# Token tower on one core: later sine units moved behind the folded products, fewer warming matmuls, and a split, packed embedding product

### Which function is being tuned?

```python
def _L0_tok_ref(input_ids, ...):
    bits = (input_ids[..., None] & 2 ** jnp.arange(16) > 0).astype(jnp.float32)
    x = jnp.sin(30 * (jnp.einsum('blc,hc->blh', bits * 2 - 1, w1) + b1))
    x = jnp.sin(30 * (jnp.einsum('blh,oh->blo', x, w2) + b2))
    x = jnp.sin(30 * (jnp.einsum('blh,oh->blo', x, w3) + b3))
    out = (jnp.einsum('blh,eh->ble', x, wo) + bo) * impulse_scale
    return out * (jnp.sum(bits, axis=-1, keepdims=True) > 0)

def _L0_attn_ref(x, ...):
    xn = _rmsnorm(x, rms_mix_w)
    g, v, d = xn @ Wg.T + bg, xn @ Wv.T + bv, xn @ Wd.T + bd
    x = x + _scan_causal(sigmoid(g) * tanh(v), 0.001 + 0.998 * sigmoid(d))
    xn = _rmsnorm(x, rms_ffn_w)
    return x + (silu(xn @ W_gate.T) * (xn @ W_up.T)) @ W_out.T

def _L0_ffn_ref(x, ...):
    h = float2fix(x @ w1 + b1, 8)
    h = float2fix(pwlin_gelu_basic(h, 8, 8), 8)
    return float2fix(h @ w2 + b2, 8)

h = _L0_tok_ref(x, ...)
h = h + _L0_attn_ref(_layernorm(h), ...)
h = h + _L0_ffn_ref(_layernorm(h), ...)
```

### What was edited?

- Units 5 to 7 are now worked behind the folded products of iteration 0, and units 8 to 11 behind those of iteration 1; none is left between the gate/up products. The order of the twelve units, their banks and the place of their range reductions change with it.
- `keep_warm` calls: seven of 7, 2, 2, 2, 4, 8, 6 matmuls become four of 9, 1, 1, 3.
- For chunks 1 to 7 the embedding is two fp32r matmuls of 128 rows for each 128 tokens, from hi and lo parts of sines and weights; ScalarE makes the hi parts (two more copies a chunk), VectorE the lo part (one more subtraction). Chunk 0 keeps the plain product.
- In the prologue the bits of a chunk pair are taken one pair at a time between other VectorE work, and the folded weights are split half by half. The w2 hi and lo parts are made between the gate/up products of iteration 1. Some staging buffers move.

```diff
-WARM = (7, 2, 2, 2, 4, 8, 6)
-UNITS = (0, 0), (0, 1), (1, 0), (2, 0), (0, 2), (0, 3), (1, 1), (1, 2), (1, 3), (2, 1), (2, 2), (2, 3)
-EARLY = 6
+WARM = (9, 1, 1, 3)
+UNITS = (0, 0), (0, 1), (1, 0), (2, 0), (0, 2), (1, 1), (1, 2), (0, 3), (1, 3), (2, 1), (2, 2), (2, 3)
+EARLY, MID = 5, 8
...
# TensorE
             def embed(c, first):
                 wait(pe, x3_rdy, c, 1)
+                if first:
+                    wait(pe, x3_lo, c, 0)
                 for t in range(NT):
-                    mm = pe.matmul(rowb[t // 2][:, t % 2 * D:(t % 2 + 1) * D], x3[0:HB, first % 2, t * P:(t + 1) * P],
-                                   wemb[0:HB, :], start=True, stop=True)
+                    dst, tok = rowb[t // 2][:, t % 2 * D:(t % 2 + 1) * D], slice(t * P, (t + 1) * P)
+                    if first:
+                        pe.matmul(dst, x3_main[:, tok], we_main[:], start=True, stop=False)
+                        mm = pe.matmul(dst, x3_rest[:, tok], we_rest[:], start=False, stop=True)
+                    else:
+                        mm = pe.matmul(dst, x3[0:HB, 0, tok], wemb[0:HB, :], start=True, stop=True)
...
                         sine_product(0)
                         sine_product(1)
-                        keep_warm(trb[1], WARM[5])
                         sine_product(2)
                         pe.wait_ge(loads["small"], NSMALL)
                         pe.wait_ge(s_const, 9)
                         fold_transpose()
-                        keep_warm(trb[1], WARM[6])
-                        for n in range(3, EARLY):
-                            sine_product(n)
+                        sine_product(3)
+                        sine_product(4)
                         fold_weights(0)
...
                     if first == 1:
                         pe.wait_ge(s_whi, KD)
                         pe.wait_ge(s_wlo_v, 2 * KD)
+                        pe.wait_ge(s_tok_t, MID)
                     for f in range(FS):
                         gate_up(i, first, f)
-                        if first == 1:
-                            sine_product(EARLY + f)
...
+                if first == 0:
+                    for n in range(EARLY, MID):
+                        if n > EARLY:
+                            wait(pe, gvd_th, i, n - EARLY + 2)
+                        sine_product(n)
...
                 if first == 1:
+                    for n in range(MID, MID + 3):
+                        wait(pe, gvd_th, i, n - MID + 3)
+                        sine_product(n)
                     wait(pe, h3_rdy, i - 1, 2)
                     keep_warm(rowb[1], WARM[2], sines3[:, 0])
                 if active(first, 1):
                     wait(pe, xn3_rdy, i - 1, 1)
                     to_columns(xn, t4_mm)
                 if first == 1:
-                    keep_warm(rowb[1], WARM[3], sines3[:, 0])
+                    wait(pe, gvd_th, i, NG)
+                    sine_product(MID + 3)
...
                 if first == 0:
-                    keep_warm(trb[1], WARM[4], sines3[:, 0])
+                    pe.wait_ge(s_tok_t, EARLY + 1)
+                    keep_warm(trb[1], WARM[3], sines3[:, 0])
...
# ScalarE
+            def take_sines_hi(c, parity):
+                wait(act, x3_rdy, c, 1)
+                nc.scalar.activation(x3_rest[0:HID], x3[0:HID, parity], ACT.Copy)
+                nc.scalar.activation(x3_main[0:HID], x3[0:HID, parity], ACT.Copy).then_inc(x3_hi[0], 1)
+
+            def embedding_hi():
+                nc.scalar.activation(we_rest[:], wemb[:], ACT.Copy)
+                for part in range(2):
+                    ins = nc.scalar.activation(we_main[part * HID:(part + 1) * HID], wemb[0:HID], ACT.Copy)
+                ins.then_inc(s_wehi, 1)
...
                         if first == 1:
-                            if f:
-                                sine(EARLY + f - 1)
-                            if f < FS:
-                                turns_of(EARLY + f)
+                            if f in (1, 2):
+                                sine(EARLY + f)
                             if f == 3:
                                 scaled_hi(2, "w1", st_w1, wf1, None, QUANT)
+                            if f == 4:
+                                scaled_hi(3, "w2", st_w2, wf2, None, 1.0)
...
+                        if f == FS - 1 and first != 1 and active(first, 0):
+                            take_sines_hi(i + 1, 1 - parity)
...
                 if first == 1:
-                    scaled_hi(3, "w2", st_w2, wf2, None, 1.0)
+                    for n in range(MID, MID + 3):
+                        turns_of(n)
+                    sine(MID)
...
+                if first == 0:
+                    sine(EARLY)
+                    act.wait_ge(s_tok_y, 4)
+                    take_sines(i + 1, 1 - parity, pair_)
+                    embedding_hi()
+                    take_sines_hi(i + 1, 1 - parity)
                 for b in range(FF):
                     if active(first, 1):
                         ...
+                    if first == 1:
+                        if b < 3:
+                            sine(MID + 1 + b)
+                        elif b == 3:
+                            take_sines(i + 1, 1 - parity, pair_ if parity == 0 else (pair_ + 1) % NPAIR)
+                            take_sines_hi(i + 1, 1 - parity)
...
# VectorE
+                def sines_lo():
+
+                    wait(dve, x3_hi, i, 1)
+                    V.tensor_tensor(x3_main[HID:], x3[0:HID, 1 - parity], x3_rest[0:HID].bitcast(F32),
+                                    ALU.subtract).then_inc(x3_lo[0], 1)
...
-                        if first == 1:
-                            reduce(EARLY + f)
-                            if f in (3, 4):
-                                half_lo(4, st_w1, wf1, QUANT, f - 3)
+                        if first == 1 and f in (3, 4):
+                            half_lo(4, st_w1, wf1, QUANT, f - 3)
+                        if first == 1 and f == FS - 1:
+                            half_lo(5, st_w2, wf2, 1.0, 0)
+                            half_lo(5, st_w2, wf2, 1.0, 1)
...
                     stats(lambda t: h3[:, 1 - parity, t], st3, mv3, c, st3_rdy, mv3_rdy)
+                    if first == 1:
+                        reduce(MID)
...
                 if active(first, 2):
                     for half in range(2):
                         final(i - 2, parity, half, down_bank[half])
+                if active(first, 0) and first > 1:
+                    sines_lo()
...
                 if active(first, 0):
                     lo_parts(i, t3_hi, xta, t3_lo)
+                if first == 0:
+                    dve.wait_ge(s_wehi, 1)
+                    V.tensor_tensor(we_rest[0:HB], wemb[0:HB], we_rest[0:HB].bitcast(F32), ALU.subtract).then_inc(s_wehi, 1)
+                if first in (0, 1):
+                    sines_lo()
```

More of the change, by code:

```diff
@@ L104, in tower @@
         st_gu = arena[:, 11776:14848]
-        st_w1 = arena[:, 14848:16896]
+        st_w1 = place["num"]
         assert used == 18944 and 5 * 1024 + 2048 + 3072 == 10240
[L108 to L111, removed]
+        turns = place["grid"][:, 4 * CH:7 * CH].rearrange("p (j n) -> p j n", n=CH)
+        whole = place["grid"][:, 7 * CH:8 * CH]
         wt = sb("sine_weights", [P, 3 * P])
@@ L121, in tower @@
         sw = sb("sw", [P, RA, CH])
+        bits_f = sw[0:2 * BITS, 0:NPAIR]
+        bits_i = bits_f.rearrange("p j n -> p (j n)").bitcast(I32)
         ffn = sb("ffn", [P, FF, CH], F32R)
-        st_w2 = sb("st_w2", [P, FF * D])[:]
+        st_w2 = place["h3"]
         def pair(name, blocks, width):
@@ L134, in tower @@
         wemb = sb("wemb", [P, D])
+        we_main, we_rest = (sb(f"wemb_{s}", [P, D], F32R) for s in ("main", "rest"))
+        x3_main, x3_rest = (sb(f"sines_{s}", [P, CH], F32R) for s in ("main", "rest"))
         b2t = sb("b2t", [P, D])
@@ L191, in tower @@
         s_wchi = sem("folded_hi")
+        s_wehi = sem("embedding_hi")
         K = {}
@@ L203, in tower @@
             ("gu_mm", 2 * FS), ("out_mm", FS), ("t4_mm", KD), ("f1_mm", FF), ("f2_mm", 2)))
+        x3_hi, x3_lo = (stage(n, 1) for n in ("x3_hi", "x3_lo"))
         x3_rdy, h_rdy, xs_hi, gvd_th, sq_rdy, t3_hi = (stage(n, k) for n, k in (
@@ L298, in unit_bank @@
         def unit_bank(n):
-            return mmb[n % 4] if n < EARLY else trb[1]
+            return (mmb[0], mmb[1], mmb[2], mmb[3], mmb[0], trb[1], mmb[2], mmb[3], mmb[2], mmb[3], mmb[0], mmb[1])[n]
         fold_bank = mmb[2:4]
@@ L359, in _ @@
             nc.gpsimd.memset(x3[HID:, 0], 1.0).then_inc(s_const, 1)
+            pool.wait_ge(s_const, 9)
+            nc.gpsimd.memset(x3_rest[HID:96].bitcast(F32), 1.0).then_inc(s_const, 1)
+            nc.gpsimd.memset(x3_rest[96:].bitcast(F32), 0.0).then_inc(s_const, 1)
+            pool.wait_ge(s_const, 11)
             pool.wait_ge(s_fold, 2)
             nc.gpsimd.memset(x3[HID:, 1], 1.0).then_inc(s_const, 1)
-            pool.wait_ge(s_const, 10)
```

(82 more changed lines are left out.)

### What did one profiled run look like?

One profiled execution on the slowest core, in us unless ns is written; L12 is line 12 of the kernel. 1 busy time (PEld: TensorE's weight loads), 2 busy tenths in 40 slices (PEclk: granted clock), 3 DMA queues, 4 the chain that ended last, 5 costly groups with the idle time before them and its releaser, 6 DMA issues.

```text
span 501.5 us, 7007 instructions
## 1 busy us (share of the span) xinstructions
PE 471.8 (94%) x2336; PEld 393.1 (78%) x2336; DVE 384.2 (77%) x626; ACT 311.2 (62%) x479; POOL 119.2 (24%) x150
## 2 busy tenths in 40 slices
PE   7867999799999999999999999999999999999965
PEld 5544778578898889888888889888988898789754
DVE  5375667859988797789787989688887977885585
ACT  2385455499248944697449844993489446950692
POOL 1063140222422052206121412223220622000000
PEclk9887999899999999999999999999999999999969
DMA  7600000000001000100010000100010001000101
GB/s 232 241 1 1 1 1 0 0 2 1 1 1 43 2 0 1 42 0 0 0 42 0 0 0 0 42 0 0 0 42 0 0 0 42 0 1 2 42 0 43
DMA packets 7860, 10.35 MB, mean 21 GB/s; under 512 B 735, under 2 KB 6946, under 8 KB 7842
## 3 DMA queue, kind: packets, MB, share of 16 engines
q1 hardware_dynamic: 7842, 10.12, 6.1%
HBM read 5.93 MB, written 4.19 MB: 20 GB/s over the span
## 4 chain that ended last, share of the span: by engine, by line
PE 70%; DVE 11%; ACT 6%; issue 4%; POOL 3%; POOLq 0%; DVEq 0%; ACTq 0%
PE bank L498 40%; PE bank L514 17%; DVE arena L1001 3%; PE bank L525 3%; DVE st L965 2%; PE bank L453 2%; POOL rstd L409 2%; PE bank L491 2%; PE bank L628 2%; DVE arena L1007 2%; ACT arena L822 2%; PE bank L431 2%; DVE arena L1042 1%; ACT arena L698 1%; ACT arena L689 1%
## 5 line engine op out<-in xcount | busy, mean ns | idle before, releaser
L514 PE MATMUL bank<-wout,sw 128*128 128x256 f32 x384 | 85.5, 379 | 0.0
L514 PEld LDWEIGHTS bank<-wout,sw 128*128 128x128 f32 x384 | 72.4, 190 | 10.2 <-issue 0.5
L498 PE MATMUL bank<-xt_a_hi,wgu_hi 128*128 128x512 f32 x192 | 79.2, 412 | 0.8 <-issue 0.4
L498 PE MATMUL bank<-xt_a_lo,wgu_hi 128*128 128x512 f32 x192 | 74.9, 390 | 0.0
L498 PE MATMUL bank<-xt_a_hi,wgu_lo 128*128 128x512 f32 x192 | 74.8, 390 | 0.0
L932 DVE TENSOR_TENSOR arena<-arena 128x1024 f32<-128x1024 f32 x32 | 39.9, 1247 | 27.0 <-ACT arena L698 27.0
L525 PE MATMUL bank<-wf_hi,ffn 128*128 128x256 f32 x224 | 54.1, 283 | 0.0
L525 PE MATMUL bank<-wf_lo,ffn 128*128 128x256 f32 x224 | 53.3, 279 | 0.0
L498 PE MATMUL bank<-xt_b_hi,wf_hi 128*128 128x512 f32 x128 | 51.2, 400 | 0.0
L498 PE MATMUL bank<-xt_b_hi,wf_lo 128*128 128x512 f32 x128 | 50.5, 395 | 0.0
L498 PE MATMUL bank<-xt_b_lo,wf_hi 128*128 128x512 f32 x128 | 50.5, 395 | 0.0
(11 more groups left out here) (122 smaller groups left out, 913.5 us busy)
## 6 DMA issues: line engine op xcount, KB each, us to landing
out<-arena SPq DMA_DIRECT2D x7, 512.0 KB, 2.9
arena<-w_gu SPq DMA_DIRECT2D x1, 1536.0 KB, 8.4
arena<-f_w SPq DMA_DIRECT2D x1, 1024.0 KB, 12.2
st_w<-f_w SPq DMA_DIRECT2D x1, 1024.0 KB, 14.0
arena<-w_gvd SPq DMA_DIRECT2D x1, 768.0 KB, 4.8
arena<-w_out SPq DMA_DIRECT2D x1, 768.0 KB, 10.1
out<-arena SPq DMA_DIRECT2D x2, 256.0 KB, 2.1
arena<-ids SPq DMA_DIRECT2D x2, 128.0 KB, 3.3
```

Source lines behind the costliest of these rows:

```text
L498: mm = pe.matmul(dst, lhs, rhs, start=n == 0, stop=n == len(terms) - 1)
L514: mm = pe.matmul(dst, sw[:, a, rows_], wout[0][:, f, :], start=f == 0 and t % 2 == 0, stop=f == FS - 1 and t % 2 == 1, skip_group_check=True)
```

### What were the times without the change?

| | |
|---|---|
| median of 3 runs | 503.09 us (503.03 to 503.78) |
| profiled execution | 503.27 us, span 501.5 us |
| PE (TensorE matmul) busy | 471.8 us, 94% |
| PEld (weight load) busy | 393.1 us, 78% |
| DVE (VectorE) busy | 384.2 us, 77% |
| ACT (ScalarE) busy | 311.2 us, 62% |
| POOL (GpSimd) busy | 119.2 us, 24% |
| mean granted TensorE clock | 0.973 |

### What happened to the run time?

Change in run time: +0.5%.

The changed kernel takes 505.63 us (median of 20 runs, 503.18 to 506.92) against 503.25 us before (20 runs, 501.12 to 503.78). The ratio is 1.005, 95% interval 1.0037 to 1.0062: slower, by half a per cent. The profiled execution took 505.18 us, with a span of 503.4 us.

What follows compares the result with a forecast made beforehand. The prediction took the steady kernel to be bound by TensorE, with each chunk's embedding on the chain. Its terms, -4.1 - 5.2 - 3.0 + 3.0 + 1.5 + 2.5, summed to -5.3 us, or 497.8 us, range 493.5 to 501.3 us.

Steps and rivals of the forecast that it cites:

- Five steady embeddings save 0.82 us each, -4.1 us: Steady loop, five chunks behind chunks 1 and 2: eight fp32r matmuls (0.91 us) replace four plain f32 (1.73 us); -4.1 us.
- Six sine products of 0.86 us leave the gate/up stage, -5.2 us: Gate/up stage of iteration 1, where PE has no gap: six sine products of 0.86 us each leave it; -5.2 us.
- The first 20 us give 3.0 us: First 20 us: warming no longer delays sine products 2 and 3 (about 2.2, 2.7 us); clock may fall, so -3.0 us.
- The embeddings of chunks 1 and 2 wait for lo parts, +3.0 us: End of the prologue: both embeddings now wait for lo parts behind the split, about +1.5 us each; +3.0 us.
- A range reduction ahead of the third norm, +1.5 us: Iteration 1: a range reduction now stands ahead of the third norm and costs +1.5 us.
- ScalarE's added sines and copies ahead of the split, +2.5 us: ScalarE chain, 98.07 to 109.99 us: three sines and three copies of about 0.6 us each enter; +2.5 us counted.
- this way to the other side: Prologue: ScalarE's extra work delays gate/up of iteration 2, thinner warming leaves half clock; 504.5 us; slower given 0.05.

### Why was the prediction wrong?

Forecast were 497.8 us and a faster kernel; measured were 505.63 us, against 503.25 us before. The main cause is TensorE's clock. The changed kernel leaves out more than half of the matmuls that kept TensorE busy in the gaps of the prologue (31 become 14) and opens longer gaps itself. So TensorE runs at half clock from 10 to 25 us, from 48 to 57 us and for much of 113 to 121 us. With nothing done but idle matmuls put back into most of these gaps, the changed kernel took 496.61 us, 9.0 us less. That this lies beside the forecast is in part luck: the first stretch then gives 6.5 us where the forecast had 3.0 us, and the wait of chunk 1 costs more than it had.

The forecast was -5.3 us and the profiled spans differ by +1.9 us, so 7.2 us are to be explained. 2.5 us of them lie ahead of the first folded product, 2.2 us between it and gate/up of iteration 1, 0.9 us in that gate/up stage, 1.4 us in the gate/up stage of iteration 2 and 0.2 us in the rest. The terms of the forecast, one by one, against the measured spans:

- "Five steady embeddings save 0.82 us each, -4.1 us": right. From the scale transposes of iteration 2 to the end the kernel is 3.9 us shorter. With the plain embedding put back this stretch grew by 4.3 us.
- "Six sine products of 0.86 us leave the gate/up stage, -5.2 us": right in mechanism. The stretch became 4.3 us shorter; the rest is the first gate/up matmuls at reduced clock. With the gaps warmed it is 5.5 us shorter. But for units 8 to 11 the gain is only an exchange: with those four units put back, and the gaps cold, the stage grew by 3.95 us and the way to the next gate/up shrank by 3.66 us.
- "The first 20 us give 3.0 us": this is the step that failed first. The forecast took the 2.2 and 2.7 us by which the warming held up two sine products and took off about 2 us for a slower clock. Measured at the first folded product, the gain was 0.5 us. With 14 warming matmuls put back in their places it was 4.5 us (29.43 against 33.88 us), and in another execution of the same instructions 6.5 us (27.40 us). The new order was worth more than forecast, and the half clock took nearly all of it.
- "The embeddings of chunks 1 and 2 wait for lo parts, +3.0 us": right in mechanism, and too small. For chunk 1, the time from the transposes to gate/up grew by 3.7 us (2.71 to 6.36 us); with the gaps warmed it is 4.96 us. So 1.4 us of this are the clock and 2.3 us the wait, where 1.5 us were forecast. For chunk 2, gate/up starts 2.6 us behind the end of the split (113.10 to 115.74 us), where it was 0.2 us, and 1.8 us with the gaps warmed: 1.6 us for the wait, 0.8 us for the clock. Eight packed matmuls take 0.95 us at full clock and about 1.9 us here. With these lo parts made first and the gaps left cold the time fell by only 1.4 us; with the gaps warmed the same order gave 1.8 us.
- "A range reduction ahead of the third norm, +1.5 us": right where it stands, but not in what it cost. Counted from the folded products, the transposes behind the norm start 1.6 us later (9.18 against 7.59 us). By the squares on ScalarE only 0.4 us of this is left (14.23 against 13.87 us): the chain before led through two warming matmuls there (2.54 us at 93.73 us), and it no longer does.
- "ScalarE's added sines and copies ahead of the split, +2.5 us": right. From the squares to the end of the hi parts ScalarE takes 14.4 us (97.38 to 111.78 us), where it took 11.9 us. So the way to gate/up of iteration 2 grew by 0.4 + 2.5 + 2.6 us = 5.5 us. The forecast had 5.5 us for it too, by luck: one term was too large and one too small.
- Missing from the sum: the clock behind the new gaps. Ahead of 113.86 us PE had waited 4.75 us, and the 48 gate/up matmuls behind it took 12.36 us, against 11.16 us before the change. Ahead of 48.66 us it had waited 3.6 us. The transposes there took 1.97 us instead of 1.10 us, and the gate/up matmuls 12.03 us instead of 10.91 us at full clock.

The prediction named this way to the other side, the whole prologue at the half clock and 504.5 us, and gave a slower kernel a chance of 0.05. It treated the clock as a discount on one term, although the diff takes 14 warming matmuls out of the first 20 us and thins the later ones. Every wait that it added to the prologue was also a place where the clock could fall. The Trainium skill lists this in "TensorE: Matmul & The Clock Gate", in the section "Why this matters for your kernels": to avoid throughput drops in the middle of a kernel, leave no long idle gaps between bursts of matmuls. Two stretches of this trace agree: behind waits of 3.6 and 4.75 us the clock was 0.50 and 0.63, against 1.00 and 1.00 before. In the first stretch PE waited only 1.7 and 2.3 us at a time, and the clock then stayed at 0.50 while PE was busy from 15 to 25 us. Idle gaps alone do not account for that.

What stays open: the time is not split exactly between the cold stretches. Only the first was warmed alone (2.6 us by the medians, 3.9 us by the spans); the others were warmed together with it. By the spans all the warming gave 9.9 us. 6.0 us of them lie ahead of the first folded product, where the same instructions differ by 2.0 us between two executions, and 3.9 us behind it. Open too is why some executions of a kernel are slower. Four of the changed kernel had a mean granted clock of 0.971 to 0.974, as high as the kernel before (0.973), and took 506.28 to 506.67 us. Five with 0.954 took 504.04 to 505.75 us. The mean clock does not rank the executions of one kernel, and no trace of such a slower one exists.

### What carries over to other kernels?

Warming matmuls are part of the schedule: when they are cut, or when a change opens a wait on TensorE, read the granted clock of the work behind the gap and price that work at half pace, not the gap alone. If a reorder that shortens a wait gives less than it should, look whether the matmuls behind it became slower; refill the gaps, and only then judge the reorder. Work moved out of a full TensorE stage can gain nothing if its companions on the other engines then stand in the chain of the next stage, as with four of the six sine units here.

### What did the runs show of the hardware?

- A busy PE can stay at half clock for long. The changed kernel's PE was busy for all of 15 to 25 us and its granted clock there was 0.50, with plain f32 products of 512, 384 and 256 columns. From 10 to 25 us PE was busy for 12.73 of the 15 us, about as long as before (12.61 us), at 0.50 against 0.89. With the 14 idle matmuls put back, the same stretch shows 12.04 us busy at 0.93, and in an execution with the later gaps warmed too 11.19 us at 1.00. The busy share did not tell the pace of the work in it.
- Added idle work made the kernel shorter. In the three profiled variants of the changed kernel with the 14 matmuls back the first folded product starts at 27.40, 27.43 and 29.43 us, and in the four without them at 31.42 to 33.64 us.
- The same instructions do not always get the same clock. The first 25 us of PE's program are the same in the changed kernel and in the runs with the lo parts first, with the plain embedding and with units 8 to 11 back. Their clock from 10 to 25 us was 0.50, 0.50, 0.60 and 0.60, and their first folded product started at 33.43, 33.64, 31.42 and 31.50 us. With the plain embedding the clock was back at 1.00 from 23 us on, and in the changed kernel only from 27 us on, although PE was busy without a gap from about 15 us in both. The Trainium skill, "TensorE: Matmul & The Clock Gate", Part 1, says that the same kernel can show a different number of slow matmuls from run to run; these four kernels, alike up to there, agree.
